# A recommender layer: the order of table splitting, spreading and one-hots in the prologue

**Profiler page.** One profiled execution on the slowest core, in us unless ns is written; L12 is line 12 of the kernel. 1 busy time (PEld: TensorE's weight loads), 2 busy tenths in 40 slices (PEclk: granted clock), 3 DMA queues, 4 the chain that ended last, 5 costly groups with the idle time before them and its releaser, 6 DMA issues.

```text
span 643.0 us, 10544 instructions
## 1 busy us (share of the span) xinstructions
PE 601.3 (94%) x3684; PEld 458.7 (71%) x3684; DVE 390.6 (61%) x905; ACT 350.5 (55%) x889; POOL 453.4 (71%) x484
## 2 busy tenths in 40 slices
PE   1983679999999999999999999999999999999997
PEld 1433558778786877878786877868786877868875
DVE  6467755748475665748475665747565665847370
ACT  0676715637464645737464554737464564736661
POOL 6777777777777777777777777777777777777300
PEclk9985899999999999999999999999999999999999
DMA  8963463636373643737373553636373543637230
GB/s 262 402 144 32 50 72 36 89 31 95 27 97 27 86 39 37 87 26 98 26 98 27 61 64 31 93 26 97 26 98 27 68 56 31 95 27 99 16 73 2
DMA packets 54682, 46.24 MB, mean 72 GB/s; under 512 B 9443, under 2 KB 46195, under 8 KB 53875
## 3 DMA queue, kind: packets, MB, share of 16 engines
q0 software_dynamic: 15360, 15.76, 29.0%
q1 hardware_dynamic: 39300, 30.21, 21.6%
HBM read 44.87 MB, written 1.06 MB: 71 GB/s over the span
## 4 chain that ended last, share of the span: by engine, by line
PE 86%; ACT 4%; DVE 4%; DMA 3%; issue 2%; SPq 1%; DVEq 0%
PE ps_l L324 19%; PE ps_g L358 17%; PE ps_l L304 16%; PE ps_g L297 10%; PE ps_l L312 8%; PE ps_t L275 4%; PE ps_mlp L383 3%; DMA hot_raw<-hot_t 2%; PE ps_mlp L380 2%; ACT gram L489 2%; ACT xg L750 2%; DMA rot_pairs<-s_scratch 1%; PE s_bank L282 1%; PE ps_g L350 1%; PE ps_mlp L390 1%
## 5 line engine op out<-in xcount | busy, mean ns | idle before, releaser
L260 POOL DMA_INDIRECT emb<-tables,base_and_raw x480 | 453.2, 944 | 149.3 <-issue 144.8
L750 ACT COPY xg<-linT 64x256 f32<-64x256 f32 x256 | 162.6, 635 | 148.4 <-DVE linT L612 145.4
L489 DVE COPY gram<-ps_g 32x64 f32<-32x64 f32 x512 | 136.5, 267 | 43.2 <-PE ps_g L297 36.6
L489 ACT COPY gram<-ps_g 32x64 f32<-32x64 f32 x512 | 137.7, 269 | 31.9 <-PE ps_g L297 26.2
L304 PE MATMUL ps_l<-wz_sb,linT 128*128 128x256 f32 x512 | 127.0, 392 | 0.0
L324 PE MATMUL ps_l<-wpo_sb,rot_pairs 128*128 128x256 f32 (+1 forms) x544 | 123.2, 382 | 0.0
L358 PE MATMUL ps_g<-hot_tab,one_hot 128*128 128x448 bf16 x588 | 115.8, 352 | 3.5 <-DVE one_hot L590 3.5
L324 PEld LDWEIGHTS ps_l<-wpo_sb,rot_pairs 128*128 128x128 f32 (+1 forms) x544 | 100.8, 190 | 17.8 <-issue 5.3
L304 PEld LDWEIGHTS ps_l<-wz_sb,linT 128*128 128x128 f32 x512 | 94.2, 194 | 16.2 <-issue 3.6
L358 PEld LDWEIGHTS ps_g<-hot_tab,one_hot 128*128 128x128 bf16 x588 | 57.5, 98 | 54.5 <-DVE one_hot L590 3.9
L616 DVE TENSOR_REDUCE s_part<-xg 128x64 f32<-128x512 f32 x64 | 43.5, 681 | 56.8 <-ACT xg L750 56.8
(11 more groups left out here) (79 smaller groups left out, 325.1 us busy)
## 6 DMA issues: line engine op xcount, KB each, us to landing
rot_pairs<-s_scratch SPq DMA_DIRECT2D x15, 544.0 KB
emb<-tables,base_and_raw POOLq DMA_INDIRECT x480, 3.3
rot_pairs<-s_scratch SPq DMA_DIRECT2D x15, 512.0 KB
hot_raw<-hot_t SPq DMA_DIRECT2D x2, 1568.0 KB, 10.5
wpo_sb<-wpo_a SPq DMA_DIRECT2D x1, 2176.0 KB, 25.4
rot_pairs<-wpo_b SPq DMA_DIRECT2D x1, 2176.0 KB, 30.9
wz_sb<-wz_t SPq DMA_DIRECT2D x1, 2048.0 KB, 17.6
wpi_sb<-wpi_t SPq DMA_DIRECT2D x1, 1024.0 KB, 20.2
```

The costliest lines, as they stand in the source:

```text
L260: nc.gpsimd.indirect_dma_start(out=emb[:, parity, c, :], out_offset=None, in_=rows, in_offset=bass.IndirectOffsetOnAxis(ap=row_of[:, t * F ...
L489: last = copy(dst, src)
L750: last = nc.scalar.copy(xg[g * E:(g + 1) * E, parity, :, f0:f0 + KQ], src.rearrange("p k b -> p b k"))
```

**Starting point.**

- time, median of 3 runs: 643.99 us (643.88 to 644.79)
- the profiled execution: time, span: 644.85 us, 643.0 us
- busy: PE, DVE, ACT, POOL: 94%, 61%, 55%, 71%
- the chain that ended last: PE, ACT, DVE, DMA: 86%, 4%, 4%, 3%
- POOL: gathers busy, idle before them: 453.2 us, 149.3 us, of it 144.8 "issue"
- fourth transposes of tiles 13 and 14 start at: 534.98 us, 571.41 us
- seven exact products (14 matmuls), from 31.54 and from 40.05 us: 5.43 us, 7.12 us

**Computes.**

```python
emb = tables[jnp.arange(F)[None, :], sparse]            # B x F x E
Lz = jnp.einsum('bfe,dfe->bd', emb, Wz) + bz
inner = jnp.einsum('bie,bje->bij', emb, emb)
Lp_inner = jnp.einsum('bij,dij->bd', inner, Wpi) + bpi
s = emb.sum(axis=1)
outer = s[:, :, None] * s[:, None, :]
Lp_outer = jnp.einsum('bij,dij->bd', outer, Wpo) + bpo
L1 = Lz + Lp_inner + Lp_outer + B1
h = jnp.tanh(jnp.concatenate([L1, dense], axis=1) @ W1 + b1)
h = jnp.tanh(h @ W2 + b2)
out = (h @ W3 + b3)[:, 0]
```

**Change tried.** It reorders calls and leaves every operation as it is. On TensorE the second exact product of tile 1 comes ahead of tile 0's third transposes. On VectorE and ScalarE the pieces of the tables go further ahead: those of the first table before the spreading copies of tile 0's quarter 0 or right after them, those of the second before quarters 2 and 3. In the first step VectorE makes tile 2's one-hots (`mark_hot`) and two sums before `form_pairs` instead of after it.

```diff
@@ TensorE
             fetch_exact(1, 0)
+            fetch_exact(1, 1)
             transposes(0, 0, 1, 2)
-            fetch_exact(1, 1)
             transposes(0, 0, 1, 3)
@@ VectorE, step
                 quarter_in(t, parity, 1)
-                if first:
-                    form_pairs(b)
                 if not last:
                     mark_hot(t + 1)
                 quarter_sum(t, parity, 0)
                 quarter_sum(t, parity, 1)
+                if first:
+                    form_pairs(b)
@@ VectorE, prologue
-            split_pieces(2, 4)
+            split_pieces(2, C1)
             quarter_in(0, 0, 0)
             pick_hot(0, 0, 0)
-            split_pieces(4, C1)
+            take_mid(C1 - 2)
+            take_mid(C1 - 1)
             quarter_sum(0, 0, 0)
             quarter_in(0, 0, 1)
             pick_hot(0, 0, 1)
-            split_pieces(C1, 10)
+            take_high(C1)
+            take_high(C1 + 1)
             quarter_sum(0, 0, 1)
+            split_pieces(C1 + 2, 11)
+            pick_hot(1, 1, 0)
+            split_pieces(11, PIECES)
             quarter_in(0, 0, 2)
-            pick_hot(1, 1, 0)
-            split_pieces(10, 13)
+            take_mid(PIECES - 2)
+            take_mid(PIECES - 1)
             quarter_in(0, 0, 3)
             pick_hot(1, 1, 1)
             quarter_sum(0, 0, 2)
             quarter_sum(0, 0, 3)
-            split_pieces(13, PIECES)
-            take_mid(PIECES - 2)
-            take_mid(PIECES - 1)
@@ ScalarE, prologue
-            split_pieces(2, 4)
+            split_pieces(2, C1)
             spread_quarter(0, 0, 0)
-            split_pieces(4, C1)
+            mid_part(C1 - 2)
+            mid_part(C1 - 1)
+            high_parts(1)
             spread_quarter(0, 0, 1)
-            high_parts(1)
-            split_pieces(C1, 10)
-            spread_quarter(0, 0, 2)
-            split_pieces(10, 13)
-            spread_quarter(0, 0, 3)
-            split_pieces(13, PIECES)
+            piece_to_psum(C1)
+            piece_to_psum(C1 + 1)
+            split_pieces(C1 + 2, PIECES)
             mid_part(PIECES - 2)
             mid_part(PIECES - 1)
+            spread_quarter(0, 0, 2)
+            spread_quarter(0, 0, 3)
```

**Predicted.** It took VectorE and ScalarE to bound the prologue and GpSimd's gathers to cap the end: of about 9 us saved at most 1.2 survive, so 643.99 - 1.2 is about 642.8, given as 642.9 us, range 642.3 to 644.7.

**After the run.** Run time stayed within half a per cent, down by 0.35%.

| kernel | median, us | runs, us | ratio to the kernel before |
|---|---|---|---|
| before | 645.58 | 20, 643.35 to 647.58 | |
| changed | 643.18 | 20, 642.99 to 644.24 | 0.9965 (0.9955 to 0.9974) |

By the ratio the change made the kernel 0.35% faster, 2.3 us; the two medians differ by 2.40 us. The two profiled executions are closer: 644.85 and 643.73 us, with spans of 643.0 and 641.9 us.

What follows compares the result with a forecast made beforehand.

Steps and rivals of the forecast that it cites:

- The gathers cap the gain: Later tiles: GpSimd's gathers, 37.5 us a tile without waits, let at most 1.2 of TensorE's 9 us lead survive.
- The savings in the prologue: Prologue: tile 0's half sums 5.5 us earlier, the 3.5 us one-hot wait gone, TensorE out about 9 us earlier.
- The cap at tile 15's third transposes: Tile 15: its 24th gather lands at 597.8 us, only 1.2 us ahead of the third transposes at 599.01.
- The wait that could let the clock fall: Before tile 15's third transposes: a wait of about 2.4 us lowers TensorE's clock, costing 1.7 us; 644.5 us, slower 0.10.
- The size of the gain, and the chance of it: Whole kernel: 1.2 us off 643.99 us; faster by over 0.2% 0.36, within 0.2% 0.54.

**Why the prediction was right, and where it missed.**

**The gathers cap the gain: right, and the main cause of the outcome.** It said that TensorE would leave the prologue about 9 us earlier and that the gathers would let through 1.2 us of it. TensorE's lead over the kernel before, in microseconds, at three places of the profiled executions:

| kernel | tile 0's outer products | tile 15's third transposes | its fourth |
|---|---|---|---|
| one-hots ahead of the pairs alone | 3.7 | 2.0 | 1.6 |
| new order of the prologue alone | 6.3 | 1.9 | 1.6 |
| both, the change | 9.5 | 1.8 | 1.6 |
| both, with 29 gathers a tile | 9.8 | 9.8 | 9.8 |

The two halves alone took 643.34 and 643.32 us and both together 643.18: whatever the lead, tile 15's fourth transposes start as the last gather lands, at 605.43 to 605.50 us, and the work behind them follows. With one gather a tile left out from tile 2 on, the changed kernel took 635.37 us, 10.1 us below the 645.47 us of before; the kernel before with the same gathers left out took 645.65. So the gathers cost the change about 8 us, 643.18 less 635.37, and cost the kernel before nothing. The mechanism is a race of paces: a gather every 1.25 us is 37.5 us a tile of thirty, and TensorE needs 36.4, so it catches up by 1 us a tile. The kernel before reached the end of the gathers without having to wait for one; with a lead from the prologue TensorE runs into them some tiles sooner.

**The savings in the prologue: right, with one term missing.** VectorE was to finish tile 0's half sums at 52.6 us instead of 58.1, 5.5 us earlier, and did so at 53.0 (the last sum started at 52.44 and took 0.58 us); tile 0's third transposes were forecast at 42.4 and came at 42.31. The wait of 3.5 us for the one-hots went. The lead of about 9 us was 9.5: TensorE began the half sums 5.05 us earlier (53.17 instead of 58.22), the one-hots gave 3.53, and a further 0.9 us that wasn't forecast came between the two, where for instance twelve matmuls (L304) took 4.20 us instead of 4.92.

**The cap at tile 15's third transposes: right in kind, off in size.** It took a landing of 3.3 us after the start for every gather, which is the median, and from that a gain of 1.2 us. The 24th gather of tile 15 started at 594.66 us and the transposes behind it at 597.21, so it took at most 2.55 us; the gain there was 1.8 us. Then the last gather, started at 602.14 and landed 3.31 us later, held the fourth transposes at 605.50, 1.6 us earlier than before.

**The wait that could let the clock fall: it didn't come.** It was forecast as 2.4 us before tile 15's third transposes, with a fall of TensorE's clock that would eat the gain. It lasted 0.42 us, because tile 14's last gather took 4.2 us to land instead of 3.3 and left a lead of 2.4 us there, not 3.6, and because tile 15's 24th landed sooner. The granted clock was 1.00 from 560 to 601 us.

**The size of the gain, and the chance of it: missed.** The step that failed is the starting point, 643.99 us, a median of three runs. In 20 runs the kernel before had a median of 645.58 and ran from 643.35 to 647.58; the changed one ran from 642.99 to 644.24. So the gain is 0.35%, 2.3 us, where 1.2 was said, and "within 0.2%" had been given the larger chance. That the time of 642.9 us came within 0.3 us of 643.18 is partly luck. The rows came from an execution of 644.85 us, and the base taken was 0.86 us below it, while the gain taken off was some 0.4 us smaller than the 1.6 us that the trace shows at tile 15's fourth transposes; the two misses partly cancel.

The 2.40 us between the two medians are made up of three parts: 1.12 between the two profiled executions, 0.73 by which the median of before lies above its profiled execution, and 0.55 by which that of the changed kernel lies below its own. The last part fits the end of the kernel: in the profiled execution the last two groups of products took 1.12 and 0.59 us, in a stretch with a granted clock of 0.67. In an execution with the new order of the prologue alone, where they took 0.71 and 0.38 us, the time was 643.12. Why the clock was low there isn't shown.

The scatter of before lies in the prologue, as far as its profiles show: TensorE's granted clock is 1.00 from 100 to 643 us, and no gather takes up what the prologue loses. Two places can be named. In one execution the seven bfloat16 products behind the wait for the one-hots took 4.15 us at a granted clock of 1.00, and in an execution of the kernel before with fewer gathers 5.83 us at 0.55, so this place can move an execution by 1.7 us. With the wait removed and the gathers out of the way six runs lay within 1.5 us, against 4.4 us of eleven runs of the kernel before. The other is the first exact product at 17 us, which took 8.46 us in the first of these two executions and 7.07 in the second; TensorE began the half sums at 58.22 and at 57.07 us. The changed kernel loses microseconds in the prologue too (at its sums of 53.17 us the granted clock is 0.50), but its lead of 9.5 us pays for them: what TensorE loses there it would have spent waiting for gathers. How the scatter of all runs divides over these places wasn't separated.

The Trainium skill says in "TensorE: Matmul & The Clock Gate", Part 1, that the clock has two rates, half and full, and that how much work of a kernel runs at the lower one differs from run to run. The traces agree as far as they go, with 5.83 us at 0.55 and 4.15 us at 1.00, means of a stretch, for the same products in two executions.

**What to carry to other kernels.**

Before counting what a shorter prologue brings, compare the paces of the engines that run on through the main loop: the one without waits, here GpSimd with 37.5 us a tile, fixes when its last item comes, and time saved elsewhere counts only up to the slack at that item. The slack is read at the end of the trace, and not in the stretch that is changed; two halves of a change that each reach it bring no more together. Where a kernel's runs scatter, a median of three is no basis for a gain of 0.2%, and a lead that is then spent in waits can still buy steadiness: the 20 runs of the changed kernel lie within 1.25 us, those of before within 4.2.

**What the hardware showed that was not expected.**

A gather's instruction lasts 0.944 us, but its landing came from at most 2.55 to 4.2 us after its start among the last two tiles, and up to 8.3 us in the whole span. The landing view of the changed kernel gives 3.2 us as the shortest, but it has no time for the gather of 2.55 us, whose bound is the start of the transposes that waited for it; with 29 gathers a tile the shortest in that view was 2.3 us. So a slack of 1.2 us at one gather couldn't be forecast from the median. The Trainium skill, "Perfetto Trace Analysis", in "DMA Instruction — SWDGE (GPSIMD)", says that the profile ends such an instruction when the descriptors are written and not when the data has moved; the trace agrees, 0.944 against a median of 3.3 us.

A wait of 3.53 us for the one-hots left TensorE's clock at 1.00 for the products behind it. With the new order of the prologue alone a wait of 1.93 us left it at 1.00 too, and in the same order with 29 gathers a wait of 2.10 us was followed by 0.53. The length of the wait alone didn't decide it.
